# Spectral mixing as VectorE products with whole weight rows, summed over partitions by TensorE

## The diff under test

The 32 column transforms' matmul groups of an image come first, in four steps, straight from T1 (the copies to T1s are gone), and VectorE scales each step's 256 modes into xds, now one 128x1024 tile (channels of both halves on partitions, all modes of a half along the free axis). The weights are then taken by output channel: unit k holds the whole rows of outputs 2k and 2k+1, 128 partitions x 2 x 1024 numbers, loaded in pieces of 8 KB into a ring of four. VectorE multiplies each unit in place by xds, broadcast over the two outputs (both operands lie in SBUF). TensorE sums over the 64 inputs of each half with four matmuls of 512 moving columns; their weights are a window of zeros with one column of ones for each half, shifted by the output, so that output o lands on partitions o and 64+o, and all 64 outputs accumulate in two PSUM banks. Units 0 to 7 come two to a slot in slots 4 to 7, the others one to a slot. At the end of the stage ScalarE copies the two banks to SBUF, and 32 transposes with 8 copies fill V; ScalarE has no other part in stage B. xds and ofs lie in the space of kvs, which stage B does not use otherwise.

```diff
+RW = 4
+STEPS = 4
+VG = 8
...
+    for half in range(2):
+        t[C * half:C * (half + 1), C_SUM + C * half + C - 1] = 1.0
...
+def units_of(s):
+    if s < STEPS:
+        return ()
+    return (2 * (s - STEPS), 2 * (s - STEPS) + 1) if s < TURN else (s,)
+def loads_of(s):
+    if s < TURN:
+        return ((0,), (1,), (2,), (3,), (), (4, 5), (6, 7), (8, 9))[s]
+    return (s + 2,) if s + 2 < SEG else ()
+def unit_uses(k, r):
+    return k // RW + 1 if isinstance(k, int) else (k - r) // RW + 1
...
-        T1s = sb("T1s", [P, 2, 2, C])
-        wm = sb("wm", [P, 2, C, 2 * MODES])
-        xds = sb("xds", [P, 2, MODES, 2])
-        ofs = sb("ofs", [C, 2, MODES])
+        wm = sb("wm", [P, RW, 2, MODES * MODES])
         Vs = sb("Vs", [2 * MODES, 2, KH])
         x1o = sb("x1o", [P, 2, 2, GP])
         xd = sb("xd", [C + 1, 2, 4, GP])
         V = xd[0:MODES, :, :, :].rearrange("m a g f -> m (a g f)").rearrange("m (o h k) -> m o h k", o=C, h=2)
         kvs = sb("kvs", [P, 2, 4, J * KV])
+        xds = kvs[:, 0, 0:2, :].rearrange("p g f -> p (g f)")
+        ofs = kvs[:, 1, 0:2, :].rearrange("p g f -> p (g f)")
         Us = kvs[:, 0, 0:2, 0:W]
...
             def load_mixing(n, s, u):
-                if u % 2 == 0:
-                    at_least(sp, mixed, SEG * n + s - 2)
+                for k in loads_of(s) if isinstance(s, int) else (s + 2,):
+                    r = (k if isinstance(k, int) else u + 2) % RW
+                    used = value(sp, SEG * n + k - RW + 1)
+                    lead(sp)
+                    at_least(sp, mixed, used)
                     for half in range(2):
-                        sp.dma_start(wm[C * half:C * (half + 1), u // 2 % 2, :, :],
-                                     w_modes[half][:, :, bass.ds(MODES * s, 2 * MODES)]).then_inc(wm_loaded[u // 2 % 2], 16)
+                        sp.dma_start(wm[C * half:C * (half + 1), r, :, :],
+                                     w_modes[half][:, bass.ds(2 * k, 2), :]).then_inc(wm_loaded[r], 16)
...
-            def coldct(n, s, u):
-                k = SEG * n + s
-                pe.wait_ge(t1_staged, k + 1)
-                at_least(pe, xds_ready, 2 * k)
-                for half in range(2):
-                    for v in range(2):
-                        last = mm_(ps_b[0][C * half:C * (half + 1), 0:MODES], T1s[:, v, half, :], Dc[:, v, :],
-                                   start=(v == 0), stop=(v == 1))
+            def coldct(n, t):
+                if t == 0:
+                    ready, kept = value(pe, 2 * (n + 1)), value(pe, SEG * (n + 1))
+                    lead(pe)
+                    pe.wait_ge(t1_written, kept)
+                    pe.wait_ge(t1_adjusted, ready)
+                at_least(pe, xds_ready, STEPS * n + t)
+                for i in range(MODES // STEPS):
+                    kh = MODES // STEPS * t + i
+                    for half in range(2):
+                        for v in range(2):
+                            last = mm_(ps_b[0][C * half:C * (half + 1), MODES * i:MODES * (i + 1)],
+                                       T1[:, v, MODES * half + kh, :], Dc[:, v, :], start=(v == 0), stop=(v == 1))
                 last.then_inc(coldct_done, 1)
-            def mix(n, s, u):
-                k = SEG * n + s
-                scaled, loaded = value(pe, 2 * (k + 1)), value(pe, 32 * (SEG // 4 * n + uses(s, u, 4)))
-                kept = value(pe, k)
+            def mix(n, k):
+                scaled = value(pe, SEG * n + k + 1)
                 lead(pe)
-                pe.wait_ge(xds_ready, scaled)
-                pe.wait_ge(wm_loaded[u // 2 % 2], loaded)
-                at_least(pe, ofs_ready, kept)
-                for kw in range(MODES):
-                    last = mm_(ps_b[1][0:C, 2 * kw:2 * kw + 2], wm[:, u // 2 % 2, :, MODES * (u % 2) + kw],
-                               xds[:, u % 2, kw, :], start=True, stop=True)
+                pe.wait_ge(wm_scaled, scaled)
+                for o in (2 * k, 2 * k + 1):
+                    for m in range(2):
+                        last = mm_(ps_b[1 + m][:, :], summing[:, C - 1 - o:3 * C - 1 - o],
+                                   wm[:, k % RW, o % 2, GP * m:GP * (m + 1)], start=(o == 0), stop=(o == C - 1))
                 last.then_inc(mixed, 1)
-            def modes_to_partitions(n, s):
-                kept, left = value(pe, SEG * n + s + 1), value(pe, SEG * n + s)
+            def modes_to_partitions(n):
+                kept, scaled = value(pe, 2 * (n + 1)), value(pe, STEPS * (n + 1))
                 lead(pe)
                 pe.wait_ge(ofs_ready, kept)
-                at_least(pe, v_written, left)
-                for half in range(2):
-                    last = nc.tensor.transpose(ps_b[2][0:MODES, C * half:C * (half + 1)], ofs[:, half, :], ident[0:C, 0:C])
-                last.then_inc(of_transposed, 1)
-            def stage_b(n, s, u):
-                if not is_end(s):
-                    coldct(n, s, u)
-                if reached(s, 2):
-                    modes_to_partitions(n, s - 2)
-                if reached(s, 1):
-                    mix(n, s - 1, (u - 1) % TURN)
-                if is_end(s):
-                    modes_to_partitions(n, SEG - 1)
+                pe.wait_ge(xds_ready, scaled)
+                for g in range(VG):
+                    left = value(pe, VG * n + g - 2)
+                    if g >= 3:
+                        lead(pe)
+                        pe.wait_ge(v_written, left)
+                    for i in range(MODES // VG):
+                        kh = MODES // VG * g + i
+                        last = nc.tensor.transpose(ps_b[g % 3][0:MODES, P * i:P * (i + 1)],
+                                                   ofs[:, MODES * kh:MODES * (kh + 1)], ident)
+                    last.then_inc(of_transposed, 1)
+            def stage_b(n, s):
+                if s < STEPS:
+                    coldct(n, s)
+                for k in units_of(s):
+                    mix(n, k)
...
+            for s in range(SEG):
+                stage_b(0, s)
+            modes_to_partitions(0)
...
-            def scale_spectrum(n, s, u):
-                k = SEG * n + s
-                dve.wait_ge(coldct_done, k + 1)
-                at_least(dve, mixed, k - 1)
-                for half in range(2):
-                    h = slice(C * half, C * (half + 1))
-                    v_.tensor_scalar(xds[h, u % 2, :, half], ps_b[0][h, 0:MODES], rstd[h, 0:1], None, op0=ALU.mult)\
-                        .then_inc(xds_ready, 1)
+            def scale_spectrum(n, t):
+                if t == 0:
+                    for k in range(2):
+                        at_least(dve, kv_stored[k], 16 * (SEG // 2) * n)
+                dve.wait_ge(coldct_done, STEPS * n + t + 1)
+                at_least(dve, wm_scaled, SEG * n)
+                width = MODES * MODES // STEPS
+                v_.tensor_scalar(xds[:, width * t:width * (t + 1)], ps_b[0][:, 0:width], rstd[:, 0:1], None, op0=ALU.mult)\
+                    .then_inc(xds_ready, 1)
+            def scale_weights(n, k, r):
+                dve.wait_ge(xds_ready, STEPS * (n + 1))
+                dve.wait_ge(wm_loaded[r], 32 * (SEG // RW * n + unit_uses(k, r)))
+                v_.tensor_tensor(wm[:, r, :, :], wm[:, r, :, :], xds.unsqueeze(1).broadcast_to([P, 2, MODES * MODES]),
+                                 op=ALU.mult).then_inc(wm_scaled, 1)
+            def stage_b(n, s, u):
+                if isinstance(s, int):
+                    if s < STEPS:
+                        scale_spectrum(n, s)
+                    for k in units_of(s):
+                        scale_weights(n, k, k % RW)
+                else:
+                    scale_weights(n, s, u % RW)
...
-            def stage_rows(n, s):
-                k = SEG * n + s
-                at_least(act, coldct_done, k)
-                for half in range(2):
-                    last = copy(T1s[:, :, half, :], T1[:, :, bass.ds(MODES * half + s, 1), :].rearrange("w v k c -> w v (k c)"))
-                last.then_inc(t1_staged, 1)
-            def keep_mixed(n, s):
-                k = SEG * n + s
-                act.wait_ge(mixed, k + 1)
-                at_least(act, of_transposed, k)
-                copy(ofs[:, :, :], ps_b[1][0:C, 0:2 * MODES].rearrange("o (m h) -> o h m", h=2)).then_inc(ofs_ready, 1)
-            def keep_modes(n, s):
-                act.wait_ge(of_transposed, SEG * n + s + 1)
-                copy(V[:, :, :, bass.ds(s, 1)].rearrange("m o h k -> m h (o k)"),
-                     ps_b[2][0:MODES, 0:P].rearrange("m (h o) -> m h o", h=2)).then_inc(v_written, 1)
-            def stage_b(n, s, u, rows_piece=None):
-                if not is_end(s):
-                    stage_rows(n, s)
-                if rows_piece:
-                    rows_piece(0)
-                if reached(s, 2):
-                    keep_modes(n, s - 2)
-                if rows_piece:
-                    rows_piece(1)
```

(67 more changed lines are left out.)

## The program it belongs to

```
x = x + spectral(gn(x))        # weights1, weights2: 64 x 64 x 32 x 32 each
x = x + sampled_attention(gn(x))

def spectral(x):
    x_dct = dct1_2d(x)
    low  = einsum('bixy,ioxy->boxy', x_dct[:, :, :32, :32],  weights1)
    high = einsum('bixy,ioxy->boxy', x_dct[:, :, -32:, :32], weights2)
    return dct1_2d(zeros with low in the first 32 rows and high in the last 32)

def sampled_attention(x):
    Q, K, V, off = four 1x1 convolutions (off from Q: 4 positions a pixel)
    Kg, Vg = rows of K and V gathered at the pixel plus off, clipped
    return sum over r of sigmoid(Q . Kg[r] / 8) * Vg[r]
```

## Where the time went without the edit

| | |
|---|---|
| measured time | 20927.14 us |
| profiled execution's own time | 20946.57 us, span 20944.8 us |
| mean granted TensorE clock | 0.512 of full |
| TensorE matmul / weight load busy | 8751.8 / 7966.8 us (42% / 38%) |
| VectorE busy | 10195.7 us (49%) |
| ScalarE busy | 1647.7 us (8%) |
| GpSimd busy | 15247.6 us (73%) |
| chain that ended last | GpSimd 72%, issue 23%, TensorE 3% |
| first gather starts at | 766.6 us |
| mixing matmuls of image 0 start | 127.7 to 410.8 us |
| DMA packets | 2191706, of them 1399312 under 512 B |

### One profiled run, no edit

One profiled execution on the slowest core, in us unless ns is written; L12 is line 12 of the kernel. 1 busy time (PEld: TensorE's weight loads), 2 busy tenths in 40 slices (PEclk: granted clock), 3 DMA queues, 4 the chain that ended last, 5 costly groups with the idle time before them and its releaser, 6 DMA issues.

```text
span 20944.8 us, 290552 instructions
## 1 busy us (share of the span) xinstructions
PE 8751.8 (42%) x46598; PEld 7966.8 (38%) x46598; DVE 10195.7 (49%) x17651; ACT 1647.7 (8%) x5619; POOL 15247.6 (73%) x16132
## 2 busy tenths in 40 slices
PE   8635353453534435354443534435343453521111
PEld 8634243442534334343343524435243342511111
DVE  2444554445544455445554455544555445544444
ACT  1000000000000000000000000000000000000000
POOL 0477777777777777777777777777777777777777
PEclk9555555555555555555555555555555555555555
DMA  8446454554536545374443745446454564532222
GB/s 165 148 102 121 121 147 111 110 117 125 149 100 114 121 129 143 97 118 119 136 135 97 121 120 139 125 101 119 124 144 114 109 119 121 149 80 67 69 68 65
DMA packets 2191706, 2450.47 MB, mean 117 GB/s; under 512 B 1399312, under 2 KB 1432080, under 8 KB 2189968
## 3 DMA queue, kind: packets, MB, share of 16 engines
q1 hardware_dynamic: 1469072, 965.58, 22.3%
q0 software_dynamic: 516096, 1058.00, 20.8%
q10 hardware_dynamic: 204800, 411.14, 5.5%
HBM read 1896.45 MB, written 536.87 MB: 116 GB/s over the span
## 4 chain that ended last, share of the span: by engine, by line
POOL 72%; issue 23%; PE 3%; POOLq 1%; DVE 0%; DMA 0%; ACTq 0%; ACT 0%; SPq 0%; DVEq 0%
POOL rows L514 72%; PE ps_b L620 1%; PE ps_b L565 1%; PE ps_b L543 1%; POOLq L171 0%; PE ps_b L603 0%; POOLq L178 0%; PE ps_b L552 0%; PE ps_b L593 0%; ACTq L371 0%; DMA rows<-kv_rows,idx 0%; ACTq L366 0%; ACT T1s L999 0%; POOLq L128 0%; DMA x<-x1o 0%
## 5 line engine op out<-in xcount | busy, mean ns | idle before, releaser
L514 POOL DMA_INDIRECT rows<-kv_rows,idx x16128 | 15247.4, 945 | 5684.3 <-issue 4916.6
L669 PE MATMUL ps_y<-cst,ysum 128*64 128x128 f32 x4096 | 1058.6, 414 | 11608.5 <-DVE ysum L930 6601.6
L669 PEld LDWEIGHTS ps_y<-cst,ysum 128*64 128x64 f32 x4096 | 551.7, 158 | 11863.8 <-issue 11788.1
L921 DVE TENSOR_TENSOR prod<-rows,ps_a 128x1024 f32<-128x1024 f32 x1024 | 1249.8, 1221 | 7097.7 <-DMA rows<-kv_rows,idx 5676.2
L648 PE MATMUL ps_qo<-wqo,xg 65*128 65x72 f32 x8192 | 2119.3, 439 | 12.6 <-ACT wqo L999 7.4
L648 PEld LDWEIGHTS ps_qo<-wqo,xg 65*128 65x128 f32 x8192 | 2002.5, 329 | 170.6 <-issue 159.8
L620 PE MATMUL ps_b<-wkv,xd 65*128 65x128 f32 x8192 | 1953.5, 440 | 0.6 <-DMA xd<-x 0.6
L930 DVE TENSOR_REDUCE ysum<-prod 128x256 f32<-128x1024 f32 x1024 | 1930.0, 1885 | 35.0
L620 PEld LDWEIGHTS ps_b<-wkv,xd 65*128 65x128 f32 x8192 | 1934.3, 329 | 8.9 <-DMA xd<-x 0.6
L565 PE MATMUL ps_b<-xds,wm 128*64 128x2 f32 x16384 | 1843.2, 249 | 0.4
L565 PEld LDWEIGHTS ps_b<-xds,wm 128*64 128x64 f32 x16384 | 1822.4, 203 | 50.1 <-issue 50.1
(11 more groups left out here) (90 smaller groups left out, 5023.0 us busy)
## 6 DMA issues: line engine op xcount, KB each, us to landing
xa<-in_x SPq DMA_DIRECT2D x512, 512.0 KB
wm<-in_L_conv_weights SPq DMA_DIRECT2D x256, 1024.0 KB
kv_rows<-kvs ACTq DMA_DIRECT2D x256, 1024.0 KB
rows<-kv_rows SPq DMA_DIRECT2D x16384, 0.5 KB
rows<-kv_rows ACTq DMA_DIRECT2D x16384, 0.5 KB
rows<-kv_rows,idx POOLq DMA_INDIRECT x16128
x<-x1o ACTq DMA_DIRECT2D x256, 512.0 KB
xg<-x SPq DMA_DIRECT2D x1024, 128.0 KB, 3.0
```

The source lines that it names most:

```text
L514: nc.gpsimd.indirect_dma_start(out=rows[:, v, k, :], out_offset=None, in_=tab[par], in_offset=bass.IndirectOffsetOnAxis(ap=idx[:, u % RR, ...
L669: last = nc.tensor.transpose(ps_y[0:C, P * j:P * (j + 1)], ysum[:, j, :], ident)
L921: v_.tensor_tensor(prod[:, :, :].rearrange("p (j r) c -> p j r c", j=J), rows[:, v, :, 0:C].rearrange("p (j r) c -> p j r c", j=J), q_px, ...
```

## Measured

New time over old: 1.010, so slower.

The kernel after took 21136.68 us (median of four, 21136.30 to 21140.75) against 20927.53 us before: a ratio of 1.010, 95% interval 1.0084 to 1.0116. The profiled execution's span was 21134.3 us.

What follows compares the result with a forecast made beforehand. GpSimd's gathers were taken to bound the kernel behind the prologue. There, 180 us mixing plus 30 us transforms and transposes against 281 us, less about 15 us in stage C, net about 60: 20927 - 60 = 20867 us, range 20780 to 21150.

Steps and rivals of the forecast that it cites:

- That GpSimd bounds the loop: Behind the prologue: 16128 gathers at 945 ns with 0.305 us of issue between them make 20164 us.
- only the prologue could gain: Image 0's stage B, alone on the chip, counts; in the loop its other costs are worth nothing while slots stay under 20 us.
- the gathers would keep their length beside the products: In the loop: no wait of the gathers expected, as their step stayed 1.25 us beside two-operand instructions of 0.32 us.
- the way to the other side: In the loop: 224 long VectorE products hold up gathers, about 1.6 us each, 358 us, giving 21225 us; slower overall had 0.24.
- The prologue's gain: Image 0's stage B: 180 us of mixing and 30 us of transforms and transposes against 281 us; net gain about 60 us.
- The clock was expected to fall during the mixing: Image 0's stage B: TensorE's clock falls on the way, so the mixing takes some 180 us.
- not up to 7.5 us: Mixing on TensorE: eight records of a unit take up to 7.5 us, 240 us for 32 units, half at the full clock.
- the 298 GB/s taken from stage C: Image 0's stage B: 33.6 MB of weights, in long pieces at the following stage's 298 GB/s, take 113 us.
- The term put at 180 us: Image 0's stage B: the mixing takes some 180 us.
- The column transforms and the closing transposes, put at 30 us: Image 0's stage B: these two take 30 us beside the mixing.
- the old stage B, taken as 281 us: Image 0 in the kernel before: the main stretch of stage B, small matmuls and DMA at 116 GB/s, takes 281 us.
- Stage C's price of the clock: Stage C, behind image 0's stage B: starts at the lower clock and gives back about 15 us.

## Review

### Why the prediction was wrong

The prediction was 20867 us, 60 us faster; the kernel took 21136.68 us, 209 us slower than the one before. The main cause is that VectorE's new products, 128x2048 with both operands in SBUF, hold up GpSimd's gathers, and the gathers set the end. With the second operand read from PSUM (256 numbers over and over in place of the 1024 modes), and all else of the change in place, the kernel took 20808.43 us against 20918.40 us before on the same chip; with those products alone added to the kernel before, it took 21255.75 us.

- **That GpSimd bounds the loop, and that only the prologue could gain: right.** The gathers' issue time stayed at 4914 us, and stage B's other costs (VectorE's product, matmuls of 512 columns, the copies at its end) made no gather wait: with the operand in PSUM the gathers' mean was 944 ns, as before.
- **That the gathers would keep their length beside the products: the step that failed.** The prediction named this as the way to the other side, with 1.6 us for each of 224 products, 358 us in all, and 21225 us. It held it less likely, because in the kernel before two-operand instructions ran beside the gathers and their step stayed at 1.25 us. Measured, each product lengthened one gather by 1.42 us on the mean, 317 us in all. The instructions taken as evidence were short, 0.32 us at most, and in the stretch that was read none of them met a gather's start. The first lines below are of that stretch, the last two of a later image in the same trace, where one did:

```profile
1392.78 0.23 DVE L820 TENSOR_TENSOR msqs<-msq 128x64 f32<-128x64 f32 x1
1393.04 0.26 DVE L823 SCALAR_TENSOR_TENSOR st<-msqs,st 128x64 f32<-128x64 f32 x1
1393.04 0.94 POOL L514 DMA_INDIRECT rows<-kv_rows,idx  x1 [0.30 <-issue]
...
17777.03 0.23 DVE L820 TENSOR_TENSOR msqs<-msq 128x64 f32<-128x64 f32 x1
17777.08 0.99 POOL L514 DMA_INDIRECT rows<-kv_rows,idx  x1 [0.30 <-issue]
```

  At 1393.01 us one had ended and at 1393.04 the next began together with the gather, which took 0.94 us. At 17777.03 us one began 0.05 us ahead of a gather, and that gather took 0.99 us, to 0.81 us after the instruction's end. So what matters is whether such an instruction is under way when a gather starts. One shorter than the gathers' step of 1.25 us can miss every start; one of 2.29 us cannot. Each of the 224 products in the loop met exactly one gather, and delayed it until 0.81 to 0.83 us after the product's own end.
- **What is held, and by whom.** It is neither the write nor the length of VectorE's work: the same product with one operand in PSUM, 2.28 us long and with the same output in SBUF, delayed nothing. It is held for one instruction: cut into eight, with the same operands, the products cost 0.20 us each and the kernel took 20856.16 us. VectorE does not pay: the product takes 2.29 us beside gathers and 2.29 us in the prologue, without them. The page "SBUF — State Buffer" of the Trainium skill, in its section "Who interferes with whom", has a rule for this: a VectorE instruction with two SBUF inputs contends with a GpSimd instruction that reads SBUF, its second input coming through a shared read interface. The traces agree, with 2.56 us for a gather that met a product and 0.95 us for its neighbours; the gathers of this kernel take their offsets from the SBUF tile idx. That it is this read which waits was not tried apart.
- **The kernel before has no long instruction of this kind.** ScalarE copies q into PSUM ahead of VectorE's product with the rows (`ps_a<-qs`, 410.4 us in all), and the sigmoid's result is written there too, so the two long products of each group have one operand in PSUM and left the gathers at 945 ns in a thousand groups. Its longest reduction, 1.89 us with its one operand in SBUF, did no more. The longest instruction with both operands in SBUF that was found in that kernel's trace took 0.35 us. So its steady gathers said nothing about a long one, and those that were lengthened a little could have been read as a warning.
- **The prologue's gain: right in kind, mis-sized.** The prediction took 60 us; the first gather came 110.5 us earlier (656.1 us against 766.6 us). The windows of the prologue after show why (us, busy time and instructions of PE, PEld, DVE, ACT, POOL, then granted clock, DMA share, GB/s):

```profile
150.00:200.00 50.00, 41.66 (x94) 16.93 (x93) 21.94 (x10) 0.00 (x0) 0.00 (x0) 1.00 0.99 216
200.00:250.00 50.00, 38.24 (x85) 14.83 (x83) 24.07 (x11) 0.00 (x0) 0.00 (x0) 1.00 1.02 222
250.00:300.00 50.00, 37.73 (x105) 15.62 (x104) 19.47 (x9) 6.51 (x9) 0.00 (x0) 1.00 0.82 193
300.00:400.00 100.00, 90.91 (x320) 65.75 (x320) 79.72 (x126) 26.88 (x98) 0.00 (x0) 0.63 0.88 310
```

  The clock was expected to fall during the mixing; it was granted at 1.00 (2.4 GHz) for the whole of it. At that clock the four matmuls of a unit took 3.67 us, not up to 7.5 us. What bound the mixing instead were the weights: VectorE waited 73 us for them, the DMA engines were busy at a share of 0.99 to 1.02 and moved 216 to 222 GB/s, not the 298 GB/s taken from stage C. The first four units lay in the ring before the first product at 142 us (from 130 to 142 us the DMA engines moved 1 GB/s); the products of the other 28, 29.4 MB, followed one another in 4.8 us on the mean, up to 287 us. The term put at 180 us was 150 us (142 to 293 us). The column transforms and the closing transposes, put at 30 us, took 17 and 10 us, and the old stage B, taken as 281 us, took 287 us from its first matmul to the first of stage C.
- **Stage C's price of the clock: there was none.** It was taken as 15 us. From its first matmul to the first of stage D the stage took 108.3 us in both kernels, though the granted clock was 0.61 after the change and 0.78 before. The first row is of the kernel after, the second of the kernel before:

```profile
302.30:410.60 108.30, 95.48 (x339) 69.41 (x339) 84.24 (x144) 25.31 (x97) 0.00 (x0) 0.61 0.87 303
412.80:521.10 108.30, 95.95 (x338) 71.02 (x338) 84.70 (x145) 25.40 (x97) 0.00 (x0) 0.78 0.88 303
```

Together: 110.5 us gained in the prologue and 317 us lost beside the 224 products make 207 us, against 209 us between the medians. The two profiled spans differ by 189.5 us only, as the profiled execution of the kernel before was 19 us above its median.

### What to carry to other kernels

- Beside GpSimd's indirect DMAs a long VectorE instruction on two SBUF operands costs the wait to its end: 1.4 to 1.5 us for each of 2.29 us here. Cut into eight short ones it cost 0.20 us, and the kernel so changed took 20856.16 us, 62 us less than the kernel before. With one operand in PSUM nothing was lost (20808.43 us), but only 256 of the 1024 modes lay there; one that keeps all of them in PSUM was not run.
- When the bounding engine has never met the new instruction, a short relative of it is no proof. Ask whether the sample covers the moment at which the engine is sensitive (here the start of a gather), and look at the longest duration of the group, not at its mean: here 3071 ns against 1083 ns, with the same median of 945.
- A layout that looks roundabout, such as a copy to PSUM ahead of a product, may be what keeps two engines apart.

### What was not expected of the hardware

- The delay is exact: a gather that meets a two-operand product ends 0.81 to 0.83 us after the product's end, in 224 of 224 cases in the kernel after, and in 224 of 224 in the kernel before with the products added, whatever the phase. A gather needs 0.94 to 0.95 us alone, so by these numbers it had only its first 0.12 us behind it when it was let go on (an estimate).
- The edge is sharp. In the kernel before with the products added, 167 gathers were already running when a product began, and all took 0.94 to 0.95 us. In both kernels no gather was lengthened that started less than 0.03 us after the product, and every one was that started more than 0.05 us after it and before its end.
- The same rule holds at small scale: in the kernel with eight pieces a two-operand instruction of 0.19 us that ran from 1539.96 to 1540.15 us met a gather that started at 1540.01 and took 0.96 us, to 0.82 us after its end. Such a delay, 0.02 us, is easily overlooked. It was there in the kernel before too: 157 gathers started 0.03 to 0.06 us after the instruction `above<-posr,pos` of 0.19 us began, and took 0.95 to 0.97 us.
- Cutting a product of 2048 columns into eight raised its time from 2.29 to 2.76 us in all; the records of the pieces, 418 ns each, overlap.
- The weights' rows, in pieces of 8 KB, came at 216 to 222 GB/s with the DMA engines full, where the stage behind, which loads and stores planes of x, moved 310 GB/s at a share of 0.88. Why, was not tried.
